# Slot loop of a routed expert layer: the last normalisation and the scatters moved to later steps

### What is the reference?

```
xs = x * sigmoid(top logit)                  # x here is layernorm(x3)
g = ragged_dot(sorted_x, routed_gate_w, n);  u = ragged_dot(sorted_x, routed_up_w, n)
d = ragged_dot(silu(g) * u, routed_down_w, n)
routed_out = d[inv]
out = x3 + layernorm(shared_out + routed_out)
def _layernorm(x, eps=1e-05):
    m = mean(x); v = var(x)
    return (x - m) / sqrt(v + eps)
```

### What was edited?

For pair n, step by step of the loop:

- epsilon is added by ScalarE (`variance`, an Identity activation with a bias tile) in step n+3; before it was GpSimd in step n+2
- the inverse root is taken on GpSimd in step n+3; before in step n+2
- VectorE's normalisation and the sum with the third layer's output (`res`) are made in step n+4, between the two tiles' products; before at the end of step n+2
- GpSimd's scatters are made in step n+4; before in step n+3
- VectorE copies the turned rows to xgT directly behind the first tile's product; before, the statistics of pair m-2 stood between the two, and these now stand at the end of the step
- the loop makes one more step; SyncE's loads and their waits are untouched.

```diff
-            for m in range(SLOT_RING * (turns + 1), PAIRS + 3):
+            for m in range(SLOT_RING * (turns + 1), PAIRS + 4):
...
             def slots(m, r, g):                                    # GpSimd
-                j, i = m - 2, m - 3
+                j, i = m - 3, m - 4
                 if inside(j):
-                    wait_apart(pool, s["slot_mv"], 2 * (j + 1), s["const"])
-                    pool.tensor_scalar(slot_ve[:], slot_mv[r % 2][:, :, 1], 1.0, EPS, ALU.mult, ALU.add)\
-                        .then_inc(s["slot_ve"], 1)
                     wait_apart(pool, s["slot_ve"], j + 1, s["const"])
                     wait_apart(pool, s["slot_yn"], j - 1, s["const"])
-                    pool.tensor_tensor(slot_rs[r % 2][:], slot_ve[:], pow_half[:, 0:2], ALU.pow)\
+                    pool.tensor_tensor(slot_rs[(r + 1) % 2][:], slot_ve[:], pow_half[:, 0:2], ALU.pow)\
                         .then_inc(s["slot_rs"], 1)
                 if inside(i):
-                    k, _ = ring(r, g, -3)
+                    k, _ = ring(r, g, -4)
                     wait_apart(pool, s["res"], i + 1, s["const"])
...
+            def variance(j, half):                                 # ScalarE
+                if inside(j):
+                    wait(act, s["slot_mv"], 2 * (j + 1))
+                    wait(act, s["slot_rs"], j)
+                    act.activation(slot_ve[:], slot_mv[half][:, :, 1], ACT.Identity, bias=eps[:])\
+                       .then_inc(s["slot_ve"], 1)
...
+                    if i == 0:
+                        variance(m - 3, (r + 1) % 2)
...
             def slots(m, r, g):                                    # VectorE
-                j = m - 2
+                j, n = m - 2, m - 4
                 for t, i, now, one, two in tiles_of(m):
                     if now:
                         ...
-                    if i == 0 and inside(j):
-                        (idx, ysum, bn_stats, bn_aggr of pair j)
                     if i == 0 and inside(m + 1):
                         wait(dve, s["p_xgT"], m + 2)
                         wait(dve, s["p_gu"], 2 * m)
                         dve.tensor_copy(xgT[(r + 1) % 2][:], turn[:, 0:2 * P]).then_inc(s["xgT"], 1)
+                    if i == 0 and inside(n):
+                        k_, g_ = ring(r, g, -4)
+                        wait(dve, s["slot_rs"], n + 1)
+                        wait(dve, s[f"out{k_}"], 32 * g_)
+                        for k in range(2):
+                            mm = dve.tensor_scalar(res[k_][:, k, :], ysum[r % 2][:, k, :], slot_mv[r % 2][:, k, 0:1],
+                                                   slot_rs[r % 2][:, k:k + 1], ALU.subtract, ALU.mult)
+                        mm.then_inc(s["slot_yn"], 1)
+                        dve.wait_ge(s["slot_yn"], n + 1)
+                        dve.tensor_tensor(res[k_][:], res[k_][:], xg[k_][:, :, THIRD:THIRD + D], ALU.add)\
+                           .then_inc(s["res"], 1)
                 if inside(j):
-                    (normalisation and res of pair j)
+                    (idx, ysum, bn_stats, bn_aggr of pair j)
```

More of the change, by code:

```diff
@@ L79, in mixing_weights @@
            "wi": sb("wi_sb", [P, P]), "wh": sb("wh_sb", [P, P]), "rb": sb("rb", [P, 2]), "bias": sb("bias", [P, 1]),
-           "gate": sb("gate_sb", [P, E])}
+           "gate": sb("gate_sb", [P, E]), "eps": sb("eps", [P, 1])}
     for name in ("w1", "w2"):
@@ L926, in mixing_experts @@
         w3_sb, sc, sc_half, sc_prod, w3s = (mix[n] for n in ("w3", "sc", "sc_half", "sc_prod", "w3s"))
-        wi_sb, wh_sb, bias, gate_sb = (mix[n] for n in ("wi", "wh", "bias", "gate"))
+        wi_sb, wh_sb, bias, gate_sb, eps = (mix[n] for n in ("wi", "wh", "bias", "gate", "eps"))
         w1_part, w2_part, h1_part, h2_part = (mix[n] for n in ("w1", "w2", "h1", "h2"))
@@ L1130, in _ @@
             const(pool.tensor_tensor(rid[:], rid[:], quad[:].to_broadcast([P, CT]), ALU.add))
-            const(pool.memset(slot_ve[:], 0.0))
+            const(pool.memset(eps[:], EPS))
             def low_part(c, m):
@@ L1699, in slots @@
             def slots(m, r, g):
-                j = m - 2
-                k_, g_ = ring(r, g, -2)
+                j, n = m - 2, m - 4
                 for t, i, now, one, two in tiles_of(m):
@@ L1726, in slots @@
                         dve.tensor_copy(xgT[(r + 1) % 2][:], turn[:, 0:2 * P]).then_inc(s["xgT"], 1)
-                if inside(j):
-                    wait(dve, s["slot_rs"], j + 1)
-                    for k in range(2):
[L1730 to L1734, removed]
+                    if i == 0 and inside(n):
[9 more added lines that the diff above has]
+                           .then_inc(s["res"], 1)
@@ new lines, in slots @@
+                if inside(j):
+                    k_, g_ = ring(r, g, -2)
+                    wait(dve, s["p_yg"], 2 * (j + 1))
+                    wait(dve, s[f"out{k_}"], 32 * g_)
+                    dve.tensor_copy(idx[k_][:], xg[k_][:].bitcast(I32)[:, :, ROW_ID:ROW_ID + 1]
+                                    .rearrange("p k o -> p (k o)")).then_inc(s["idx"], 1)
+                    wait(dve, s["slot_ve"], j - 1)
+                    dve.tensor_tensor(ysum[r % 2][:], (xi, route)[r % 2][:, 0:2 * D].rearrange("p (k d) -> p k d", d=D),
+                                      xg[k_][:, :, SHARED:SHARED + D], ALU.add).then_inc(s["ysum"], 1)
+                    dve.wait_ge(s["ysum"], j + 1)
+                    for k in range(2):
+                        mm = dve.bn_stats(slot_stat[:, k, :], ysum[r % 2][:, k, :])
+                    mm.then_inc(s["slot_stat"], 1)
+                    wait_apart(dve, s["slot_stat"], j + 1, s["const"])
+                    for k in range(2):
+                        dve.bn_aggr(slot_mv[r % 2][:, k, :], slot_stat[:, k, :]).then_inc(s["slot_mv"], 1)
```

### What does the profiler show before the change?

One profiled execution on the slowest core, in us unless ns is written; L12 is line 12 of the kernel. 1 busy time (PEld: TensorE's weight loads), 2 busy tenths in 40 slices (PEclk: granted clock), 3 DMA queues, 4 the chain that ended last, 5 costly groups with the idle time before them and its releaser, 6 DMA issues. The chain is left out here.

```text
span 1964.0 us, 43536 instructions
## 1 busy us (share of the span) xinstructions
PE 1709.4 (87%) x12768; PEld 1243.7 (63%) x12768; DVE 1328.3 (68%) x4113; ACT 887.3 (45%) x1955; POOL 999.6 (51%) x1825
## 2 busy tenths in 40 slices
PE   4999999999999999848899999999999998568884
PEld 3566666666666666536777777777777775335552
DVE  6777777777777777634556666666666656457774
ACT  2655555555555555414444444444444443123331
POOL 5777777777777777722223333333333332237775
PEclk8999999999999999969999999999999998679997
DMA  1011111111111112010110000000001005034431
GB/s 38 10 50 49 48 48 45 41 37 46 48 48 48 48 48 94 12 33 17 54 54 28 28 28 28 28 27 27 27 27 32 22 22 188 33 105 124 121 114 26
DMA packets 78237, 95.73 MB, mean 49 GB/s; under 512 B 7046, under 2 KB 62995, under 8 KB 78160
## 3 DMA queue, kind: packets, MB, share of 16 engines
q1 hardware_dynamic: 70992, 77.91, 12.9%
q0 software_dynamic: 7168, 16.87, 2.4%
HBM read 53.14 MB, written 43.69 MB: 49 GB/s over the span
## 5 line engine op out<-in xcount | busy, mean ns | idle before, releaser
L644 ACT ACTIVATE wgu<-score 128x384 f32<-128x384 f32 x512 | 223.1, 489 | 100.1 <-PE score L468 94.9
L313 POOL TENSOR_SCALAR_AFFINE_SELECT wgu<-wgu 128x512 f32<-128x512 f32 x256 | 164.3, 642 | 152.9 <-ACT wgu L644 144.3
L1228 PE MATMUL main<-hT_high,h_high 128*128 128x512 f32 x512 | 231.9, 453 | 0.9 <-ACT hT_high L1437 0.9
L1230 PE MATMUL main<-hT_high,h_low 128*128 128x512 f32 x512 | 204.6, 400 | 0.0
L491 PE MATMUL outp<-wgu 128*64 128x256 f32 (+1 forms) x2048 | 196.0, 334 | 0.9 <-POOL wgu L313 0.8
L491 PEld LDWEIGHTS outp<-wgu 128*64 128x64 f32 x2048 | 127.8, 137 | 58.1 <-issue 17.1
L1139 POOL TENSOR_TENSOR hT_low<-wgu,hT_high 128x512 fp32r<-128x512 f32 x64 | 82.2, 1285 | 151.5 <-ACT wgu L1424 151.4
L1679 DVE SCALAR_TENSOR_TENSOR th<-th,main 128x512 f32<-128x512 f32 x64 | 43.9, 685 | 156.3 <-ACT th L1468 156.3
L1237 PE MATMUL main<-hT_low,h_high 128*128 128x512 f32 x512 | 139.1, 393 | 0.1
L525 PE MATMUL back<-wout,wgu 128*128 128x128 f32 x1024 | 131.7, 283 | 0.0
L786 DVE TENSOR_TENSOR wgu<-spread,wgu 128x512 f32<-128x512 f32 x128 | 87.0, 680 | 61.1 <-PE spread L511 56.0
(11 more groups left out here) (270 smaller groups left out, 4244.3 us busy)
## 6 DMA issues: line engine op xcount, KB each, us to landing
sorted_d<-row_buf SPq DMA_DIRECT2D x26, 772.0 KB, 3.7
xg<-sorted_d SPq DMA_DIRECT2D x48, 386.0 KB
wgu<-in_gate_up SPq DMA_DIRECT2D x4, 2048.0 KB, 10.8
xa<-in_x SPq DMA_DIRECT2D x32, 128.0 KB, 3.5
xr<-in_x SPq DMA_DIRECT2D x32, 128.0 KB, 3.2
x_d<-x SPq DMA_DIRECT2D x32, 128.0 KB, 1.9
x1c<-x_d SPq DMA_DIRECT2D x16, 256.0 KB
x1v<-x_d SPq DMA_DIRECT2D x16, 256.0 KB
```

The lines of the kernel that those rows point to most:

```text
L313: pool.affine_select(out=blocks, in_=blocks, compare_op=ALU.is_ge, fill=0.0, base=0, pattern=[[0, 4], [1, P]], channel_multiplier=-1).then ...
L644: act.activation(prob[:, h // 2 % (RING // 2), :, h % 2, :], score[h % BANKS][:, 0:SC].rearrange("p (c q) -> p c q", q=P), ACT.Exp).then_i ...
L1228: pe.matmul(main[m % 2][:, :], w[0][:, k, m * P:(m + 1) * P], src[0][:, k, :], start=(k == 0), stop=False)
L1230: pe.matmul(main[m % 2][:, :], w[1][:, k, m * P:(m + 1) * P], src[0][:, k, :], start=False, stop=False)
```

### How long did it take before?

| what | value |
|---|---|
| median of 3 runs | 1968.08 us (1967.4 to 1968.75) |
| the profiled execution's own time | 1965.75 us |
| its span in the profile | 1964.0 us |
| TensorE / VectorE / ScalarE / GpSimd busy over the span | 87% / 68% / 45% / 51% |
| the same from 1850 to 1880 us (in the slot loop) | 25.7 / 23.3 / 10.9 / 21.6 us of 30 |
| granted TensorE clock from 1850 to 1880 us | 1.00 |

### What was predicted before the run?

The prediction took a chain from buffer load round to next load, 5.2 us a step, to bound the changed kernel: 42 x (5.2 - 4.07) is 47 us, less 5 us at the end, 1968 + 42 = 2010 us, range 1989 to 2029 us.

### What happened to the run time?

The kernel now needs 2.5% more time.

| | before | after |
|---|---|---|
| time, median | 1967.74 us (1964.99 to 1968.75, 4 runs) | 2017.3 us (2014.74 to 2022.51, 4 runs) |
| ratio | 1 | 1.0254, 95% interval 1.0233 to 1.0276 |
| span of the profiled execution | 1964.0 us | 2012.7 us |
| busy from 1850 to 1880 us: TensorE / VectorE / ScalarE / GpSimd, of 30 us | 25.7 / 23.3 / 10.9 / 21.6 | 23.0 / 19.2 / 9.9 / 15.6 |
| granted TensorE clock in that stretch | 1.00 | 1.00 |

A forecast was written before the change was run, and what follows sets the result against it.

The forecast's parts named there:

- What paces the loop before: Slot loop of the kernel before: GpSimd paces most of it, one step taking 4.07 us and never idle for long.
- The ring: Changed slot loop: load, turn, copy, normalisation, sum, next load close once every step, 4.82 us, 5.2 us with queue handovers.
- handovers: Passing work between four queues in each step of the changed loop, estimated at 0.4 us in all.
- The sum over the loop: Pairs 6 to 47, 42 steps of the changed loop: 42 x (5.2 - 4.07) is 47 us more.
- the end of the loop: After the last steps: GpSimd no longer trails, its last scatters follow at once; 5 us taken off, an estimate.
- The other side: Slot loop: load lands well under 2 us, GpSimd's 0.48 us won in 42 steps, 1948 us; chance of faster 0.08.
- GpSimd's own step: GpSimd in the changed slot loop: without the epsilon's 0.48 us it alone could go on at about 3.6 us a step.

### Why was the prediction right, and where a term was off?

**The main cause.** The kernel became 49.6 us slower because the sum that frees a load buffer was put two steps later, while the number of buffers stayed at six. The load of a pair, 3.1 us, then had one step of time, and since VectorE copied the turned rows ahead of the next sum, load, turn, copy, normalisation, sum and next load closed a ring once in every step. With two more buffers and everything else of the change kept, the kernel took 1963.09 us, level with the kernel before (1965.78 us beside it); with the load alone made late in the kernel before, it took 2123.33 us. With six buffers kept and only the order of VectorE exchanged, the sum ahead of the copy, the changed kernel took 1981.42 us, so that order makes the larger part of the loss.

**What paces the loop before.** The prediction took GpSimd for the pacemaker, at 4.07 us a step. From 1768 to 1914 us its scatters alone are 26.0% of the chain of waits and time without a named releaser 49.0%, TensorE's products with the gate and up weights 1.6%, which fits. But 4.07 us is one step's figure: over the 36 steps of the loop's middle the pace was 4.18 us, since four of every six steps took about 4.07 us and the other two about 4.35 and 4.47.

**The ring.** The prediction said that load, turn, copy, normalisation and sum would close a ring in every step, and the chain of waits of the changed kernel shows these links in this order. It summed them from durations of the kernel before to 4.82 us, and to 5.2 us with an estimated 0.4 us of handovers. The changed kernel's pace is 5.20 us. That the two agree so closely is partly luck, as errors of the terms cancel: the load took 3.1 us for 3.00 and the turn 0.45 for 0.38, while the copy counted with 0.34 for 0.42 and the handovers with about 0.25 for 0.4. The Trainium skill, "DMA: Bandwidth & Descriptors", section "Rules for kernel authors", advises issuing a transfer early and waiting for it late, so that its fixed cost is overlapped. The trace agrees: the same load cost no wait with three steps of room and 22.1 us of TensorE's waits in 35 steps with one.

**The sum over the loop.** The prediction put 42 steps at 47 us. The turns of the 48 pairs span 44.9 us more than before, so this term was about right, again by errors that cancel: with 4.18 for 4.07 it would be 43 us, and the last steps of the loop, which took about 3.7 us before and 5.1 after, add to it.

**The step that failed: the end of the loop.** The prediction took 5 us off, an estimate, because GpSimd would no longer trail and its last scatters would follow at once. Measured, the stretch from the last turn to the last scatter grew by 2.3 us, from 17.9 to 20.2 us. GpSimd did trail less, but a pair now passes through one more step: behind the start of the last turn it still had five roots and twelve scatters to do, where it had four and eleven before. It did them at 3.25 us a pair at the end, 3.7 before, and that saving was smaller than the added pair. In the changed kernel with eight buffers the stretch was 20.0 us (1916.9 to 1936.9 us) and in the kernel before with eight buffers 17.9 us (1925.8 to 1943.7 us), so it belongs to the change and not to the ring. This term was off by 7.3 us and had the wrong sign. That is the whole distance between the forecast of 2010 us and the 2017.3 us measured; the 2.1 us by which the steps grew less than forecast and the 1.5 us ahead of the first turn nearly cancel.

**The other side, had the ring been open.** The prediction gave 1948 us if the load fitted into a step, from GpSimd's 0.48 us saved in 42 steps. The changed kernel with eight buffers is that case, and it took 1963.09 us, at a pace of 3.99 us a step. Its chain of waits holds TensorE's products, about two thirds of the time, and ScalarE and VectorE between them, and nothing of GpSimd. GpSimd's own step would not have come to 3.6 us either. It was 3.77 us in a step without a pause ahead of the root, because a stretch of 0.20 us ahead of its first scatter became 0.70 us: the sum that the scatter needs now stands in the same step, and in 32 of 33 steps the scatter started 0.86 to 0.91 us behind its end.

### What carries over to other kernels?

When an operation in a pipelined loop is moved to a later step, look at every buffer that it is the last to read: the wait that guards the buffer's next load does not show in the diff, and the load loses as many steps as the operation was moved, here two of three. Add up the ring from that load round to the same operation, in each engine's program order, and compare it with the pace of a step; a ring that closes in one step makes every step as long as itself, here 5.20 us where 4.18 had been enough. Adding as many buffers as the move has steps took the whole loss away here. Ordering the engine's instructions so that the operation does not stand behind something that needs the load of the same step left 15.6 us of it. And where a row names no releaser, compare the start with the ends of what the instruction reads: a constant distance in every step points at a wait.

### What did the runs show of the hardware that was not expected?

With the load alone made late in the kernel before, TensorE's turns waited 77.8 us for loads in 35 steps, against 22.1 us in the changed kernel, and its granted clock was 0.80 to 0.91 over stretches of 50 us between 1800 and 2050 us. In the changed kernel it stayed at 1.00 from 1760 to 1980 us, with TensorE busy for 23.0 us in 30. Two windows of the run with the late load (us; busy us of PE, PEld, DVE, ACT and POOL with their counts, granted clock, DMA share, GB/s):

```profile
1842.00:1849.00 7.00, 3.87 (x21) 2.42 (x20) 3.35 (x12) 1.62 (x5) 2.96 (x4) 1.00 0.25 74
...
1870.00:1877.00 7.00, 4.80 (x15) 2.56 (x14) 3.19 (x12) 1.15 (x3) 2.48 (x4) 0.74 0.23 66
```

The chain of waits of the same run shows what a step at the lower clock costs:

```profile
1871.33 3.07 DMA xg<-sorted_d
...
1875.28 2.08 PE main L1369 x2
1879.36 3.13 DMA xg<-sorted_d
```

The gate-and-up product takes 2.08 us here and 1.14 us at the granted clock of 1.00, and the turn of the ring takes 1879.36 - 1871.33 = 8.03 us instead of 7.23. A window at 0.74 holds time at both levels, 1.2 and 2.4 GHz. The Trainium skill, "TensorE: Matmul & The Clock Gate", section "Part 1: The HAM clock gate", says that the gate passes either half of the pulses or all of them and nothing between, which agrees with a product nearly twice as long. The busy share of TensorE is even higher in the slow window (4.80 us against 3.87), since the same products last longer: a busy share compares work only at one clock.
